# How two weight matrices reach the first matmuls of an attention and mixture-of-experts layer

**Trace summary.** One profiled execution on the slowest core, in us unless ns is written; L12 is line 12 of the kernel. 1 busy time (PEld: TensorE's weight loads), 2 busy tenths in 40 slices (PEclk: granted clock), 3 DMA queues, 4 the chain that ended last, 5 costly groups with the idle time before them and its releaser, 6 DMA issues.

```text
span 1456.4 us, 23220 instructions; the slowest of 8 cores (1423.9 to 1456.4 us)
## 1 busy us (share of the span) xinstructions
PE 1258.4 (86%) x7907; PEld 631.0 (43%) x7907; DVE 852.1 (59%) x1348; ACT 409.9 (28%) x468; POOL 328.3 (23%) x537
## 2 busy tenths in 40 slices
PE   0669999999998999999999688998978897998873
PEld 0335555555554545454544343444434443444221
DVE  0548888888887887788787636522212212222697
ACT  0212222222222334344434231122222322232122
POOL 0201111111110222212221400103334434342232
PEclk9989999999999999999999888999899989999997
DMA  9988988989764287567755891258577459563896
GB/s 185 205 195 109 154 149 144 160 145 157 144 131 58 67 121 115 114 131 115 120 99 103 120 176 31 91 205 301 174 242 263 145 182 335 168 215 110 276 326 263
DMA packets 56097, 238.28 MB, mean 164 GB/s; under 512 B 13791, under 2 KB 22367, under 8 KB 50736
## 3 DMA queue, kind: packets, MB, share of 16 engines
q0 software_dynamic: 29552, 153.19, 53.3%
q1 hardware_dynamic: 24128, 75.22, 15.6%
q10 hardware_dynamic: 2304, 8.39, 1.4%
HBM read 360.56 MB, written 96.47 MB: 314 GB/s over the span
## 4 chain that ended last, share of the span: by engine, by line
PE 59%; DMA 17%; DVE 10%; issue 5%; SPq 5%; POOL 2%; ACT 1%; DVEq 0%; POOLq 0%; ACTq 0%
PE pS L516 15%; DMA wring<-wxbf,widx 9%; PE pA L516 7%; PE pB L516 7%; PE pS L733 4%; PE pT L511 3%; DMA ws<-wshr 3%; DMA xtile<-x_pre 3%; PE pS L679 3%; PE pO L516 2%; DMA yb<-ysc 2%; PE pKT L516 2%; PE pA L733 2%; PE pB L733 2%; PE pO L754 2%
## 5 line engine op out<-in xcount | busy, mean ns | idle before, releaser
L390 POOL TENSOR_SCALAR ve<-mv 128x1 f32<-128x1 f32 x112 | 36.2, 323 | 727.4 <-DVE mv L920 727.2
L516 PE MATMUL pS<-wvT,xlnfm 128*128 128x512 bf16 x848 | 194.0, 382 | 0.0
L516 PEld LDWEIGHTS pS<-wvT,xlnfm 128*128 128x128 bf16 x848 | 81.4, 99 | 89.3 <-issue 3.0
L516 PE MATMUL pA<-wkT,xlnfm 128*128 128x512 bf16 x424 | 101.7, 383 | 1.4 <-ACT xlnfm L799 1.4
L516 PE MATMUL pB<-wkT,xlnfm 128*128 128x512 bf16 x424 | 100.2, 379 | 0.0
L733 PE MATMUL pS<-wring,XgT 128*128 128x512 bf16 x384 | 97.4, 399 | 0.0
L488 POOL DMA_INDIRECT ysc<-Yb,ydst x48 | 48.3, 1006 | 201.7 <-DVE Yb L1201 190.8
L917 DVE BATCH_NORM_STATS2 bnb<-xtile 128x6 f32<-128x512 f32 x80 | 55.1, 689 | 56.9 <-DMA vdec_sb<-vdec 39.4
L792 ACT ACTIVATE xln_bf<-xtile,nmr,rstd 128x1024 bf16<-128x1024 f32 x64 | 78.8, 1233 | 12.0 <-POOL nmr L395 12.0
L1208 DVE TENSOR_TENSOR htm<-pB,h 128x512 bf16<-128x512 f32 x24 | 16.6, 692 | 109.3 <-PE pB L733 109.3
L459 POOL DMA_INDIRECT wring<-wxbf,widx x48 | 48.7, 1014 | 127.0 <-DVE tokx L1193 75.7
(11 more groups left out here) (328 smaller groups left out, 2429.4 us busy)
## 6 DMA issues: line engine op xcount, KB each, us to landing
wxbf<-wexp POOLq DMA_DIRECT2D x16, 3072.0 KB, 31.2
xtile<-x_pre SPq DMA_DIRECT2D x48, 512.0 KB, 15.0
xtile<-x_own SPq DMA_DIRECT2D x16, 512.0 KB, 4.0
xscr<-xtile SPq DMA_DIRECT2D x16, 512.0 KB, 14.2
uring<-xscr SPq DMA_DIRECT2D x16, 512.0 KB, 22.6
ya<-ysc SPq DMA_DIRECT2D x16, 512.0 KB, 22.0
yb<-ysc SPq DMA_DIRECT2D x16, 512.0 KB, 23.1
out<-obuf ACTq DMA_DIRECT2D x16, 512.0 KB, 8.3
```

The lines of the kernel that those rows point to most:

```text
L516: last = pe.matmul(bank, xf[:, ch * 128:(ch + 1) * 128], wT[wname][:, ch, hf * 512:(hf + 1) * 512], start=(ch == 0), stop=(ch == 7))
```

**Timings so far.**

| what | value |
|---|---|
| time, median of 3 runs | 1458.89 us (1456.55 to 1478.02) |
| the profiled execution's own time | 1457.93 us |
| its span on the slowest core (5 of 0 to 7) | 1456.4 us |
| spans of the 8 cores | 1423.9 to 1456.4 us |
| TensorE busy | 1258.4 us (86%) |
| VectorE busy | 852.1 us (59%) |
| ScalarE busy | 409.9 us (28%) |
| TensorE busy, 0 to 40 us / 40 to 60 us | 0.00 / 9.97 us |
| TensorE busy, 60 to 80 us / 80 to 100 us | 20.00 / 7.64 us |
| TensorE busy, 100 to 400 us | 300.00 us |
| share of the time in which the DMA engines are busy, 0 to 20 / 20 to 40 / 80 to 100 us | 0.89 / 1.01 / 1.02 |
| the same, 200 to 400 us | 0.86 |

**Task.**

```python
x = x + layernorm(attn(layernorm(x)))      # x [2, 8192, 1024], 16 heads of 64
x = x + layernorm(moe(layernorm(x)))
# attn: q, k, v = h @ wq.T, h @ wk.T, h @ wv.T ; rope(q), rope(k)
#       out = ((q @ k.T / 8) * gamma**(i-j) * causal) @ v
#       return (out * silu(h @ wg.T)) @ wo.T
# moe:  top 2 of 16 experts (inner width 512) + one shared expert (inner width 1024)
```

**Patch.** wk and wv are no longer cast by GpSimd's DMA queue. SyncE loads each in two column halves as fp32, 2 KB a row, into buffers that lie where wq, wg, wo and some tiles of the later stage will be. ScalarE converts the first four chunks of each half, VectorE the last four. SyncE's first transfers are put in a new order, the prefix tables are split after tile 8, and wq, wg and wo are cast behind the scales of tiles 4, 6 and 10.

```diff
+    wstage = {(n, hf): nc.alloc_sbuf_tensor_at(f"wstage_{n}{hf}", [128, 8, 512], F32, offset=nc.lookup_mloc(t).addr)
+              for n, hf, t in (("wk", 0, wT["wq"]), ("wk", 1, wT["wg"]), ("wv", 0, wT["wo"]), ("wv", 1, q_tm))}
...
         @block.sync
-            for i in range(3):
+            sp.dma_start(out=xtile[:, 0, :], in_=x_pre_t[:, 0, :]).then_inc(s_x[0], 16)
+            sp.dma_start(out=ident[:, :], in_=ident_in[:, :]).then_inc(s_ident, 16)
+            def stage(n, hf):
+                sp.dma_start(out=wstage[n, hf][:, :, :], in_=w_in[n][:, :, hf * 512:(hf + 1) * 512]).then_inc(s_wst[n][hf], 16)
+
+            stage("wk", 0)
+            stage("wk", 1)
+            sp.dma_start(out=cos_pre_sb[:, 0:8, :], in_=cos_pre_h[:, 0:8, :]).then_inc(s_pre, 16)
...
+            for i in range(1, 3):
                 sp.dma_start(out=xtile[:, i, :], in_=x_pre_t[:, i, :]).then_inc(s_x[i], 16)
-            sp.dma_start(out=ident[:, :], in_=ident_in[:, :]).then_inc(s_ident, 16)
-            sp.dma_start(out=cos_pre_sb[:, :, :], in_=cos_pre_h[:, :, :]).then_inc(s_pre, 16)
...
+            stage("wv", 0)
+            stage("wv", 1)
             for i in range(3, XR):
                 sp.dma_start(out=xtile[:, i, :], in_=x_pre_t[:, i, :]).then_inc(s_x[i], 16)
+            sp.dma_start(out=cos_pre_sb[:, 8:NPT, :], in_=cos_pre_h[:, 8:NPT, :]).then_inc(s_pre2, 16)
...
         @block.gpsimd
-            wload("wk")
-            wload("wv")
             pool.wait_ge(s_set, 3)
             for i in range(3):
                 ln1(i)
-            for n in ("wq", "wg", "wo"):
-                wload(n)
...
             for i in range(3, NPT + 2):
                 ln1(i)
+                if i == 4:
+                    for n in ("wk", "wv"):
+                        for hf in range(2):
+                            pool.wait_ge(s_wh[n][hf], 2)
+                if i in (4, 6, 10):
+                    wload({4: "wq", 6: "wg", 10: "wo"}[i])
...
         @block.tensor
                 if i == 0:
-                    pe.wait_ge(s_w["wk"], 32)
+                    pe.wait_ge(s_wh["wk"][0], 2)
...
         @block.scalar
+            def to_bf16(n, hf):
+                act.wait_ge(s_wst[n][hf], 16)
+                act.activation(wT[n][:, 0:4, hf * 512:(hf + 1) * 512], wstage[n, hf][:, 0:4, :],
+                               AF.Identity).then_inc(s_wh[n][hf], 1)
+
             ln1(0)
+            to_bf16("wk", 0)
+            pre_xfm(0)
+            to_bf16("wk", 1)
             ln1(1)
-            pre_xfm(0)
             for i in range(NPT):
                 pre_xfm(i + 1)
+                if i == 0:
+                    to_bf16("wv", 0)
+                    to_bf16("wv", 1)
                 ln1(i + 2)
...
         @block.vector
+            def to_bf16(n, hf):
+                dve.wait_ge(s_wst[n][hf], 16)
+                dve.tensor_copy(wT[n][:, 4:8, hf * 512:(hf + 1) * 512], wstage[n, hf][:, 4:8, :]).then_inc(s_wh[n][hf], 1)
+
+            ln1(0)
+            to_bf16("wk", 0)
+            to_bf16("wk", 1)
+            ln1(1)
+            ln1(2)
             dve.wait_ge(s_pre, 48)
-            for i in range(3):
-                ln1(i)
             for i in range(NPT):
+                if i == 8:
+                    dve.wait_ge(s_pre2, 48)
                 if i >= 2:
                     dve.wait_ge(s_ps, i - 1)
                 pre_rope(i)
+                if i == 0:
+                    to_bf16("wv", 0)
+                    to_bf16("wv", 1)
                 if i + 3 <= NPT + 1:
                     ln1(i + 3)
                 pre_v(i)
```

More of the change, by code:

```diff
@@ L168, in build_nc @@
     attn_hi = A.off
+    wstage = {(n, hf): nc.alloc_sbuf_tensor_at(f"wstage_{n}{hf}", [128, 8, 512], F32, offset=nc.lookup_mloc(t).addr)
+              for n, hf, t in (("wk", 0, wT["wq"]), ("wk", 1, wT["wg"]), ("wv", 0, wT["wo"]), ("wv", 1, q_tm))}
+    assert nc.lookup_mloc(g_bf).addr - nc.lookup_mloc(q_tm).addr >= 16384
     def at(tile):
@@ L274, in build_nc @@
         s_ident, s_const, s_pre = sem("ld_ident"), sem("ld_const"), sem("ld_pretables")
-        s_w = {n: sem(f"w_{n}") for n in WNAMES}
+        s_w = {n: sem(f"w_{n}") for n in ("wq", "wg", "wo")}
+        s_wst = {n: (sem(f"w_{n}_f32_0"), sem(f"w_{n}_f32_1")) for n in ("wk", "wv")}
+        s_wh = {n: (sem(f"w_{n}_half0"), sem(f"w_{n}_half1")) for n in ("wk", "wv")}
+        s_pre2 = sem("ld_pretables2")
         s_gw, s_castb = sem("w_gate"), sem("cast_be2")
@@ L317, in _ @@
         def _(sp):
-            for i in range(3):
+            sp.dma_start(out=xtile[:, 0, :], in_=x_pre_t[:, 0, :]).then_inc(s_x[0], 16)
[5 more added lines that the diff above has]
+            sp.dma_start(out=cos_pre_sb[:, 0:8, :], in_=cos_pre_h[:, 0:8, :]).then_inc(s_pre, 16)
+            sp.dma_start(out=sin_pre_sb[:, 0:8, :], in_=sin_pre_h[:, 0:8, :]).then_inc(s_pre, 16)
+            sp.dma_start(out=vdec_sb[:, 0:8, :], in_=vdec_h[:, 0:8, :]).then_inc(s_pre, 16)
+            for i in range(1, 3):
                 sp.dma_start(out=xtile[:, i, :], in_=x_pre_t[:, i, :]).then_inc(s_x[i], 16)
-            sp.dma_start(out=ident[:, :], in_=ident_in[:, :]).then_inc(s_ident, 16)
-            sp.dma_start(out=cos_pre_sb[:, :, :], in_=cos_pre_h[:, :, :]).then_inc(s_pre, 16)
-            sp.dma_start(out=sin_pre_sb[:, :, :], in_=sin_pre_h[:, :, :]).then_inc(s_pre, 16)
-            sp.dma_start(out=vdec_sb[:, :, :], in_=vdec_h[:, :, :]).then_inc(s_pre, 16)
+            stage("wv", 0)
+            stage("wv", 1)
             for i in range(3, XR):
                 sp.dma_start(out=xtile[:, i, :], in_=x_pre_t[:, i, :]).then_inc(s_x[i], 16)
+            sp.dma_start(out=cos_pre_sb[:, 8:NPT, :], in_=cos_pre_h[:, 8:NPT, :]).then_inc(s_pre2, 16)
+            sp.dma_start(out=sin_pre_sb[:, 8:NPT, :], in_=sin_pre_h[:, 8:NPT, :]).then_inc(s_pre2, 16)
+            sp.dma_start(out=vdec_sb[:, 8:NPT, :], in_=vdec_h[:, 8:NPT, :]).then_inc(s_pre2, 16)
             sp.dma_start(out=cos_own_sb[:, :, :], in_=cos_own[:, :, :]).then_inc(s_const, 16)
@@ L543, in _ @@
                 half("wk", xf, pA[:, :], 0).then_inc(s_k0, 1)
-                if i > 0:
+                if i == 0:
+                    pe.wait_ge(s_wh["wk"][1], 2)
+                else:
                     pe.wait_ge(s_kev1, i)
@@ L550, in _ @@
                 if i == 0:
-                    pe.wait_ge(s_w["wv"], 32)
+                    pe.wait_ge(s_wh["wv"][0], 2)
                 else:
@@ L554, in _ @@
                 half("wv", xf, pS0[:, :], 0).then_inc(s_v0, 1)
-                if i > 0:
+                if i == 0:
+                    pe.wait_ge(s_wh["wv"][1], 2)
+                else:
                     pe.wait_ge(s_vev, i)
```

**Forecast.** Transfers were taken to bound the first 100 us, TensorE the prefix behind that. An earlier start of 20 us and a 14.7 us stall removed gave 35 us, less some 4 us: 1428 us, range 1417 to 1444.

**After the run.** Change in run time: +0.4%.

| what | before | after |
|---|---|---|
| time, median of 14 runs each | 1458.82 us | 1462.73 us |
| ratio after / before, with its 95% interval | | 1.004 (1.0022 to 1.0059) |
| profiled execution: own time / span of its slowest core | 1457.93 / 1456.4 us | 1463.25 / 1461.3 us |
| first state product, mean of the 8 cores | 63.9 us | 60.3 us |
| last state product (end of the prefix), mean of the 8 cores | 439.2 us | 445.5 us |

The kernel became 0.4% slower, where 2% faster was forecast. The prefix starts 3.6 us earlier and ends 6.3 us later.

The account below looks back on a forecast made before the run.

Parts of the forecast that it names:

- an earlier start of 20 us: Start of the prefix: the first V product, at 60.05 us before, would end at about 40 us, 20 us earlier.
- a stall of 14.7 us that would go: Prefix, x tile 6: TensorE's 12.36 us idle and the slow matmuls behind it would go, 14.7 us together.
- the last half of wv land at 34 us: Start of the prefix: 10.3 MB up to that half, 32 us at 320 GB/s plus 2 us to start.
- some 4 us for short rows and other costs together: Prefix: some 4 us off the gain for 2 KB rows, low-clock matmuls and x tiles sharing with postponed casts.
- the stall for x tile 6: Prefix: the tile, 14.96 us late before, would land at 52 to 58 us, wanted near 62 us.
- its strongest way to the other side: Prefix: postponed wq, wg, wo casts beside expert casts starve x tiles three times, 1470 us; chance of slower 0.04.
- Its price for the casts: Prefix: the postponed wq, wg and wo casts counted as 44 us, beside the expert casts.
- The conversions are cheap: Start of the prefix: converting the last half of wv would take 2.5 us, twice a 1024-column activation's 1.23 us.

**Why the prediction was wrong.**

The change was forecast to save 31 us, and it cost 4. Two terms of the sum failed: an earlier start of 20 us, of which 3.9 came, and a stall of 14.7 us that would go, where the waits inside the prefix grew by 9.8 us instead. The second is the larger.

**The weights' arrival.** The prediction priced wk and wv in fp32 at 320 GB/s, the plain queue's rate in the first 200 us of the kernel before, and let the last half of wv land at 34 us, with 10.3 MB moved. It landed at 52 us (49 to 54 on the eight cores), with 12.7 MB moved. The rate before was that of x tiles and tables; the weight halves are rows of 2 KB taken out of rows of 4 KB, and while almost only they were under way the busy engines moved 165 GB/s at first (4 to 10 us) and then 266 GB/s (10 to 17 us). With the same bytes in rows of 16 KB they moved 282 and 316 GB/s, wv was in at 38 us with 11.0 MB moved, and the first state product came 11.1 us earlier. The end of the first V product, forecast 20 us earlier than before the change, came 3.9 us earlier (mean of the cores); with the long rows it came 14.7 us earlier. The prediction had taken off some 4 us for short rows and other costs together; that term was mis-sized.

**The stall.** The prediction said that the stall for x tile 6 would go, which it did, and that the prefix would then be TensorE's alone, which it was not. The change puts the casts of wq and wg right ahead of the first expert cast and that of wo between it and the second. Five casts then stand behind each other on the casting queue, from 69 us on. Between 95 and 140 us the x tiles got 33 GB/s where 67 are needed, tile 16 took 61.0 us from issue to landing, and TensorE stood for 19.6 us on the slowest core. Waits inside the prefix cost 21.1 us (mean of the cores), against 11.3 us before, and the forecast had left none. The prediction named this as its strongest way to the other side, with three such stalls and 1470 us; one came. It gave 43 chances in 100 to a time within 2% of the old one, which is what came, and 53 to one more than 2% faster. Its price for the casts was their own time (44 us), not what they do to the queue beside them, and it had no rate for x beside a cast. The trace of before had one: from 164 to 180 us, beside one expert's cast, x got 0.20 MB, 12 GB/s.

**What makes x starve.** The main cause of the outcome is the length of the casts' packets in a bunch of casts, 32.8 KB on average for an expert's. With the prefix's expert casts cut into rows of 4 KB instead of 24 KB, and nothing else changed, the stall was gone on every core, the prefix ended 20.6 us earlier and the kernel took 1440.8 us (ratio to the kernel before 0.987, against 1.004). The engines were busy all the time in that run (a share of 1.00 from 100 to 400 us, against 0.82 after the change), so it was not their load. The packet counts fit turns of one packet each: while one expert was cast alone, 80 packets of the cast and 80 of x, 2.62 and 0.26 MB in 24 us, which is 11 GB/s for x. Beside the casts of wq and wg (441 and 416 packets, 7.3 KB in one of the cast) x had 65 GB/s, about its need and nothing to catch up with. Before the change two experts' casts had a gap between them in which the plain queue moved 149 GB/s; the cast of wo now stands in it. The Trainium skill, "DMA: Bandwidth & Descriptors", section "Queues, rings and completion order", states that each engine takes turns between its queues and changes only at the end of a packet. The counts in this trace agree with it.

**What was right.** The conversions are cheap: 1.91 us a half on ScalarE with 1.23 us on VectorE beside it, where 2.5 us were forecast. Without waits the prefix is TensorE's alone: from the first state product to the last it took 364.0 us in every kernel that had none. The stall for x tile 6 did go, as forecast. And what the prefix gains reaches the end: with both faults mended, shorter cast rows in the prefix and longer rows for the weights, the kernel took 1436.6 us, 0.983 of the kernel before, against 1428 us forecast, and the mean span of its cores was 30.4 us below that of before.

**What stays open.** Why rows of 2 KB move slower, and why more than the forecast 10.3 MB had been moved when the last of them was in, was not tried. Behind the prefix the changed kernel's cores took 1002.5 us on average and those of before 1006.8 us, from one profiled execution each; the reason was not looked for. Nor was it for the slowest core when both faults were mended, which took back some 8 us of what the others gained.

**What to carry to other kernels.**

Before a transfer is moved, ask what else is then on the DMA engines for several tiles on end: a short transfer with a deadline needs its share of turns, and long rows beside it take that share even if the engines have time for both. Price a load by a row of the profile with the same row length, not by the mean of its queue. And where work is moved out of one stage, look at the stage that receives it: two expert casts moved out of the prefix freed 20 us there and cost the own stage up to 48 us of waits.

**What the hardware showed that was not expected.**

- Loads of fp32 weights in rows of 2 KB, taken from rows of 4 KB, moved 165 GB/s with the engines 0.97 busy (4 to 10 us) and 266 GB/s with 0.98 (10 to 17 us); in rows of 16 KB they moved 282 and 316 GB/s. The Trainium skill, "DMA: Bandwidth & Descriptors", section "Specifications", gives 512 B as the least transfer for line rate. The measured 2 KB rows lie above that and still fall short of the longer ones, and the measurement decides here.
- Casts and x tiles beside them: x had 11.9% of the engines' time with cast packets of 13.2 KB on average, and 23.5% with packets of 4.3 KB; both queues together moved 6.68 and 7.55 MB in the 45 us. Beside an expert's cast alone, with 32.8 KB in a packet, x had 5.0%.
- Casting with the short rows was slower by little: 4.47 MB in 77.2% of 45 us are 129 GB/s, against 133 GB/s (5.21 MB in 87.2%) with the long ones, the cast of wo included in both. The price is small beside what x gains.
